# Reciprocal of the denominator in a PSUM bank, one bank for the rounding constant, and a rounding-first order on VectorE

## The chip, the core and the metric

The kernel runs on one core of a Trainium2 chip. The core has five engines that run side by side and meet through semaphores only: TensorE (PE in the profile; its weight loads are PEld), VectorE (DVE), ScalarE (ACT), GpSimd (POOL) and SyncE (SP), which here issues DMAs. SBUF is the working memory. PSUM has eight banks of 128 partitions x 512 float32, and the kernel names all eight. The metric is the device time of one execution in microseconds (us), lower is better: 1075.98 us, the median of 3 runs (1075.05 to 1076.87).

## The reference

Two layers, each with a conditioner and a feed-forward part, over x of 4 batches x 512 rows x 512 channels:

```python
# conditioner: bi_wkv(r=x, k=f, v=f, w, u, time_emb)
decay = exp(-exp(w))[None, :] * (0.5 + 0.5 * tf[:, :, 0])
ek = exp(min(k, 30.0)); ekv = ek * v
# a = a * decay + ekv_t and b = b * decay + ek_t, over the rows, forward and in reverse
euk = exp(min(u + k, 30.0))
num = nf + nb - ekv + euk * v
den = df + db - ek + euk
out = sigmoid(r) * (num / max(den, 1e-08)) * (0.8 + 0.2 * tf)

# layer 0, feed-forward: every operand goes through an 8-bit block format
scales = max(max_abs(blocks of 32) / 448, 1e-30)
q = (blocks / scales).astype(float8_e4m3fn).astype(float32) * scales
h = silu(q(y) @ q(gate_w).T) * (q(y) @ q(up_w).T)
x = x + q(h) @ q(down_w).T

# layer 1, feed-forward: 8 experts of rank 128, the top 2 by a router
x = x + sum_e combine[:, e] * (y @ Wa[e] @ Wb[e])
```

## The kernel before

The 8-bit rounding is the centre of layer 0. What has to be rounded comes in 128 units of 128 x 512 float32: 48 "w" units (pieces of the three weight matrices), 16 "y" units (tiles of the conditioner's output, the input of the gate and up products) and 64 "h" units (tiles of silu(gate) * up). A written order, UNITS, says which unit is handled in which step, and every engine runs its own loop over the steps u. The w units are in the first 64 steps, mixed with the y tiles of batch 0 and every fourth step an h unit; from then on there are h and y units only.

One unit passes through the engines like this, and each line of it is a step's work on one engine:

- VectorE, step u: `largest` (L1032, greatest magnitude of each block of 32; for an h unit `product`, L1021, makes the unit first out of ps_up and silu), `scales` (L1040, 128x16), `inverses` (L1045, 128x16).
- GpSimd, step u: `normalise` (L546, qp = src * rinv).
- ScalarE, step u+1: `round_constant` (L702, a constant for each element in PSUM, out of qp).
- VectorE, step u+2: `round_up` (L1008, qp = max(constant, LEAST) + qp) and `round_off` (L1014, qp = max(constant, LEAST) - qp). The two leave the rounded value, with its sign turned. Both read the constant from its bank, and L1014 needs the result of L1008.
- GpSimd, step u+2: `dequantise` (L552, qp = qp * scale). For a w unit PE transposes qp (L1317) and ScalarE writes the halves (L681, L687); for y and h units ScalarE writes the high half (L695), GpSimd the rest (L557), and SP transposes both with a DMA into yT or hT, which PE reads.

In a step VectorE's order is: round_up of unit u-2, then `product` and `round_off` and `largest` for an h unit, or `largest` and `round_off` for a w or y unit, then scales, cond_min of the conditioner where there is one (L962), inverses, and the rest of the conditioner's work. The constant of unit u lies in ps_o[2 + u % 2], so ScalarE may write that of unit u once round_off of unit u-2 is done (semaphore s_nq).

The conditioner works on chunks of 128 channels of one batch: 32 of them (8 conditioner passes j, 4 chunks c each). Its stages are spread over the steps by the tables in COND: transposes on PE, exponentials on ScalarE (L654, L655), cond_min (L962) and four scans on VectorE (L921, L931, L937, L948), the products L945 and L953, two products on GpSimd (L564, L570), the reciprocal on ScalarE as exp(-ln(den)) in three passes over the tile rd (`inverse_of`: L659, L661, L663), and `quotient` on VectorE: L968 and L971 read rd and refine the reciprocal, L976 makes y. For chunks of batches of layer 0 L983 stands ahead of them. Passes 0 to 5 (24 chunks) lie in the unit steps, passes 6 and 7 (8 chunks) in the expert part of layer 1.

The unit steps are followed by the expert part, where PE writes all four ps_o banks (L1378); ahead of it PE waits for the last round_off.

## Time and profile before

| | |
|---|---|
| median of 3 runs | 1075.98 us (1075.05 to 1076.87) |
| profiled execution | 1074.68 us, of which the span is 1073.0 us |
| busy: PE, DVE, POOL, ACT | 844.1, 863.8, 614.8, 579.2 us (79, 81, 57, 54% of the span) |
| L1008 and L1014 (round_up, round_off) | 128 each, 85.7 and 87.0 us, 669 and 680 ns each |
| L1040 (scales, 128x16) | 128, 54.7 us, 427 ns each |
| L546, L552, L557 (POOL) | 128, 128, 80; 1369, 1068, 1632 ns each |
| POOL waits ahead of L552 for L1014 | 231.8 us |
| chain that ended last | DVE 30%, PE 28%, issue 17%, POOL 12%, ACT 11% |
| mean granted PE clock | 0.939 |

The chain is the work that ended last, followed back from the end, step by step, to what released it. No engine holds it alone. "issue" is time for which the chain shows an engine waiting with no releaser of its own; for an engine that works strictly in its written order it mostly means that what it waited for was queued behind other work. The kernel has four stretches that are read apart below: 0 to 100 us (first weight units and the first conditioner pass), 100 to 340 us (weight units between products), 340 to 820 us (h and y units, products), 820 to 1073 us (experts).

### The profile page before, as it was taken

What the parts mean: (1) busy time and instruction counts of PE and PEld (TensorE: products, weight loads), DVE (VectorE), ACT (ScalarE), POOL (GpSimd) and SP (SyncE); (2) the same over time, 40 slices, a digit from 0 to 9 for tenths busy, and PEclk for the clock granted to TensorE, in tenths of its full rate; (3) what the DMA queues carried; (4) which work ended last, traced back from release to release, by engine and by line L of the source; (5) the groups of instructions that cost most, each with busy time, mean ns of one, the idle gap of its engine ahead of it and who ended that gap; (6) DMA issues with size and microseconds to landing.
All of it is one profiled execution on the core that took longest, in us unless ns stands there. A gap on an engine that the chain in (4) does not pass through costs nothing.

```text
span 1073.0 us, 11872 instructions
## 1 busy us (share of the span) xinstructions
PE 844.1 (79%) x3920; PEld 416.5 (39%) x3920; DVE 863.8 (81%) x1250; ACT 579.2 (54%) x883; POOL 614.8 (57%) x467
## 2 busy tenths in 40 slices
PE   1323658677677999988999988999967877879998
PEld 0111324333333444444444443445423533534554
DVE  5788697988988998998999999897893877978221
ACT  5645556474747565665565656654543644554321
POOL 3343776766666776676667777657462463463421
PEclk9999978798979999999999999999988989889999
DMA  5002322121330125212241224121365012001011
GB/s 187 30 30 78 79 69 70 50 69 54 74 118 20 30 79 157 53 37 60 55 132 40 59 62 104 32 60 30 59 196 165 2 40 78 1 1 40 1 40 40
DMA packets 113453, 69.22 MB, mean 65 GB/s; under 512 B 89072, under 2 KB 93168, under 8 KB 112752
## 3 DMA queue, kind: packets, MB, share of 16 engines
q1 hardware_dynamic: 107616, 63.22, 21.3%
q10 hardware_dynamic: 5776, 5.24, 1.6%
q8 instruction: 31, 0.51, 0.2%
q14 instruction: 30, 0.25, 0.1%
HBM read 39.08 MB, written 8.39 MB: 44 GB/s over the span
## 4 chain that ended last, share of the span: by engine, by line
DVE 30%; PE 28%; issue 17%; POOL 12%; ACT 11%; DMA 2%; SPq 0%; DVEq 0%; ACTq 0%; POOLq 0%
PE ps_gate L1234 8%; PE ps_up L1234 6%; PE ps_o L1378 5%; POOL qp L546 4%; PE ps_o L1234 4%; POOL qp L552 3%; POOL split L557 3%; DVE fwd_n L931 2%; DVE scale L1040 2%; DVE amax L1032 2%; DVE qp L1008 2%; DVE src L1021 2%; DVE fwd_d L921 2%; DVE eku L937 2%; DVE ekv L948 1%
## 5 line engine op out<-in xcount | busy, mean ns | idle before, releaser
L552 POOL TENSOR_TENSOR qp<-qp,scale 128x512 f32<-128x512 f32 x128 | 136.7, 1068 | 232.8 <-DVE qp L1014 231.8
L1234 PE MATMUL ps_gate<-wg,yT 128*128 128x512 f16 x768 | 194.8, 408 | 16.1 <-ACT silu L710 15.5
L546 POOL TENSOR_TENSOR qp<-src,rinv 128x512 f32<-128x512 f32 x128 | 175.3, 1369 | 52.0 <-DVE rinv L1045 52.0
L1234 PE MATMUL ps_o<-wd,hx 128*128 128x512 f16 x768 | 183.6, 391 | 12.0 <-DMA hx<-split 12.0
L1234 PE MATMUL ps_up<-wu,yT 128*128 128x512 f16 x768 | 181.2, 387 | 9.3 <-DVE src L1021 8.9
L695 ACT ACTIVATE split<-qp 128x512 f16<-128x512 f32 x80 | 50.4, 630 | 171.7 <-POOL qp L552 171.6
L557 POOL TENSOR_TENSOR split<-qp,split 128x512 f16<-128x512 f32 x80 | 130.6, 1632 | 11.3 <-ACT split L695 11.3
L1234 PEld LDWEIGHTS ps_gate<-wg,yT 128*128 128x128 f16 x768 | 79.0, 105 | 116.9 <-issue 24.8
L1234 PEld LDWEIGHTS ps_o<-wd,hx 128*128 128x128 f16 x768 | 76.5, 100 | 104.6 <-DMA hx<-split 13.7
L1234 PEld LDWEIGHTS ps_up<-wu,yT 128*128 128x128 f16 x768 | 75.7, 100 | 102.3 <-DVE src L1021 12.7
L574 POOL TENSOR_TENSOR wd<-qp,wd 128x512 f16<-128x512 f32 x32 | 44.5, 1391 | 117.6 <-ACT wd L765 117.6
L1032 DVE TENSOR_REDUCE amax<-src 128x16 f32<-128x512 f32 x128 | 86.4, 675 | 18.1 <-ACT src L717 18.1
L1008 DVE SCALAR_TENSOR_TENSOR qp<-ps_o,qp 128x512 f32<-128x512 f32 x128 | 85.7, 669 | 17.9 <-ACT ps_o L702 17.6
L1378 PE MATMUL ps_o<-wu,wd 128*128 128x512 f16 x384 | 91.4, 390 | 0.0
L1014 DVE SCALAR_TENSOR_TENSOR qp<-ps_o,qp 128x512 f32<-128x512 f32 x128 | 87.0, 680 | 0.1
L702 ACT ACTIVATE ps_o<-qp 128x512 f32<-128x512 f32 x128 | 76.1, 594 | 17.2 <-DVE wg L1056 7.3
L1317 PE MATMUL ps_t<-ident,qp 128*128 128x128 f32 x104 | 23.0, 361 | 58.3 <-POOL qp L552 57.4
L1021 DVE SCALAR_TENSOR_TENSOR src<-ps_up,silu 128x512 f32<-128x512 f32 x64 | 43.6, 681 | 18.7 <-PE ps_up L1234 12.5
L846 ACT ACT_TABLE_LOAD x45 | 57.7, 1283 | 0.8
L1040 DVE TENSOR_SCALAR scale<-amax 128x16 f32<-128x16 f32 x128 | 54.7, 427 | 2.3
L1378 PEld LDWEIGHTS ps_o<-wu,wd 128*128 128x128 f16 x384 | 38.7, 101 | 42.0 <-issue 4.8
L765 ACT ACTIVATE wd<-qp 128x512 f16<-128x512 f32 x32 | 20.1, 627 | 57.4 <-DVE qp L1125 57.4
(198 smaller groups left out, 1493.7 us busy)
## 6 DMA issues: line engine op xcount, KB each, us to landing
f_nat<-in_fside_BxSxS_dram SPq DMA_DIRECT2D x6, 1024.0 KB, 6.3
src<-in_L_ffn_gate_w_dram SPq DMA_DIRECT2D x16, 256.0 KB, 2.7
x_nat<-in_x_dram SPq DMA_DIRECT2D x4, 1024.0 KB, 8.3
x_res<-in_x_dram SPq DMA_DIRECT2D x16, 256.0 KB, 2.7
src<-in_L_ffn_up_w_dram SPq DMA_DIRECT2D x16, 256.0 KB, 2.6
src<-in_L_ffn_down_w_dram SPq DMA_DIRECT2D x16, 256.0 KB, 3.1
x_dram<-x_res SPq DMA_DIRECT2D x16, 256.0 KB, 2.6
x_nat<-x_dram SPq DMA_DIRECT2D x3, 1024.0 KB, 5.2
```

The lines of the kernel that those rows point to most:

```text
L546: nc.gpsimd.tensor_tensor(blocks(qp[:, u % 4, :]), blocks(src[:, u % 4, :]), spread(rinv[:, u % 4, :]), ALU.mult).then_inc(s_qp, 1)
L552: nc.gpsimd.tensor_tensor(at, at, spread(scale[:, u % 4, :]), ALU.mult).then_inc(s_deq, 1)
L557: nc.gpsimd.tensor_tensor(split[:, n % 3, 1, :], qp[:, u % 4, :], split[:, n % 3, 0, :], ALU.subtract).then_inc(s_lo, 1)
L702: nc.scalar.activation(constant_of(u), qp[:, u % 4, :], ACT.Abs, scale=1.0 / DOWN20 - 1.0).then_inc(s_rc, 1)
L846: nc.scalar.preload_act_table_set("natural_log_exp_and_others")
L1008: v.scalar_tensor_tensor(out=q, in0=constant_of(u), scalar=LEAST, in1=q, op0=ALU.max, op1=ALU.add).then_inc(s_qt, 1)
L1014: v.scalar_tensor_tensor(out=q, in0=constant_of(u), scalar=LEAST, in1=q, op0=ALU.max, op1=ALU.subtract).then_inc(s_nq, 1)
L1021: v.scalar_tensor_tensor(out=src[:, u % 4, :], in0=ps_up[:, :], scalar=-(2.0 ** (KH - KY - KW)), in1=silu[:, g % 2, :], op0=ALU.mult, op1= ...
L1032: v.tensor_reduce(amax[:, u % 2, :], blocks(src[:, u % 4, :]), AX.X, ALU.max, apply_absolute_value=True).then_inc(s_amax, 1)
L1040: v.tensor_scalar(scale[:, u % 4, :], amax[:, u % 2, :], 1.0 / (FP8_MAX * DOWN20), EPS * 2.0 ** power / DOWN20, ALU.mult, ALU.max).then_in ...
L1234: ins = t.matmul(bank_, lhs(a, k), rhs(c, k), start=first and k == 0 and n == 0, stop=last and k == nk - 1 and n == 2)
L1378: ins = t.matmul(ps_o[i][:, :], mT[:, a, e % 4, P * i:P * i + P], wb[:, c, e, :], start=e == 0 and n == 0, stop=e == NE - 1 and n == 2)
```

## The change

Three things, in one diff. For the 24 chunks of passes 0 to 5 the three passes of the reciprocal write the bank ps_o[3] in place of the SBUF tile rd, and `quotient` reads it there; the other 8 chunks keep rd. The rounding constant has the bank ps_o[2] alone, so ScalarE's round_constant of unit u waits for round_off of unit u-1. And VectorE does round_up and round_off one behind the other at the start of a step, then product, largest, scales and inverses, with cond_min behind inverses. PE gets one more wait ahead of the expert part, for the last chunk's quotient of pass 5.

```diff
--- before.py
+++ after.py
@@ -297,6 +297,10 @@
         ps_gate, ps_up, ps_t, ps_m = bank("ps_gate"), bank("ps_up"), bank("ps_t"), bank("ps_m")
         ps_turn = (ps_t, ps_m)
         ps_o = [bank(f"ps_o{i}") for i in range(NT)]
+
+        def inverse_at(j):
+
+            return ps_o[3] if j // KC < NB + 2 else rd
 
 
         s_const = sem("s_const")
@@ -393,7 +397,7 @@
 
         def constant_of(u):
 
-            return ps_o[2 + u % 2][:, :]
+            return ps_o[2][:, :]
 
         def turn(task):
 
@@ -656,11 +660,11 @@
 
             def inverse_of(j, e):
 
-                nc.scalar.activation(rd[:, :], e, ACT.Relu, bias=tiny[:, 0:1]).then_inc(s_ln, 1)
+                nc.scalar.activation(inverse_at(j)[:, :], e, ACT.Relu, bias=tiny[:, 0:1]).then_inc(s_ln, 1)
                 act.wait_ge(s_ln, j * NLN + 1)
-                nc.scalar.activation(rd[:, :], rd[:, :], ACT.Ln, bias=tiny[:, 1:2]).then_inc(s_ln, 1)
+                nc.scalar.activation(inverse_at(j)[:, :], inverse_at(j)[:, :], ACT.Ln, bias=tiny[:, 1:2]).then_inc(s_ln, 1)
                 act.wait_ge(s_ln, j * NLN + 2)
-                nc.scalar.activation(rd[:, :], rd[:, :], ACT.Exp, scale=-1.0).then_inc(s_rd, 1)
+                nc.scalar.activation(inverse_at(j)[:, :], inverse_at(j)[:, :], ACT.Exp, scale=-1.0).then_inc(s_rd, 1)
 
             def cond_ln(j, c):
                 act.wait_ge(s_cd, j * NCD + 4)
@@ -697,8 +701,8 @@
             def round_constant(u):
 
                 act.wait_ge(s_qp, u + 1)
-                if u >= 2:
-                    act.wait_ge(s_nq, u - 1)
+                if u:
+                    act.wait_ge(s_nq, u)
                 nc.scalar.activation(constant_of(u), qp[:, u % 4, :], ACT.Abs, scale=1.0 / DOWN20 - 1.0).then_inc(s_rc, 1)
 
             def silu_of(unit):
@@ -965,10 +969,10 @@
 
                 e = chunk_buffers(j, c)[0]
                 dve.wait_ge(s_rd, j + 1)
-                v.scalar_tensor_tensor(out=e, in0=e, scalar=1e-8, in1=rd[:, :],
+                v.scalar_tensor_tensor(out=e, in0=e, scalar=1e-8, in1=inverse_at(j)[:, :],
                                        op0=ALU.max, op1=ALU.mult).then_inc(s_ce, 1)
                 dve.wait_ge(s_ce, at)
-                v.scalar_tensor_tensor(out=e, in0=e, scalar=2.0, in1=rd[:, :],
+                v.scalar_tensor_tensor(out=e, in0=e, scalar=2.0, in1=inverse_at(j)[:, :],
                                        op0=ALU.subtract, op1=ALU.mult).then_inc(s_ce, 1)
                 dve.wait_ge(s_ce, at + 1)
                 if c == 0:
@@ -1176,21 +1180,16 @@
                 live = HALF <= u < NU + HALF
                 if live:
                     round_up(u - HALF)
+                    round_off(u - HALF)
                 if u < NU and unit[0] == "h":
                     product(u, unit)
-                if u < NU and unit[0] != "h":
+                if u < NU:
                     largest(u, unit, loads)
-                if live:
-                    round_off(u - HALF)
-                if unit[0] == "h":
-                    largest(u, unit, loads)
-                if u < NU:
                     scales(u, unit)
+                    inverses(u)
                 if u in COND["a1"]:
                     j, c = COND["a1"][u]
                     cond_min(j * KC + c, c)
-                if u < NU:
-                    inverses(u)
                 if u in SUMS:
                     sum_x1(SUMS[u])
                 if u in COND["b"]:
@@ -1451,6 +1450,7 @@
                     first(0, 1)
             pe.wait_ge(s_wlo, 8)
             pe.wait_ge(s_nq, NU)
+            pe.wait_ge(s_ce, (NB + 2) * KC * NCE)
             for g in range(NB * NE):
                 expert_step(g)
             second(NB - 1, NE - 1)
```

No instruction is added or taken away; each line below has moved by four lines or so in the changed file. On VectorE, the step of a weight unit (the rounding of unit 32, an h unit whose constant is in ps_o2; src is the new unit's data, amax, scale and rinv its 16 block values), before:

```order
L1008 SCALAR_TENSOR_TENSOR qp<-ps_o2,qp 128x512
L1032 TENSOR_REDUCE amax<-src 128x16
L1014 SCALAR_TENSOR_TENSOR qp<-ps_o2,qp 128x512
L1040 TENSOR_SCALAR scale<-amax 128x16
L1045 RECIPROCAL rinv<-scale 128x16
```

and now:

```order
L1012 SCALAR_TENSOR_TENSOR qp<-ps_o2,qp 128x512
L1018 SCALAR_TENSOR_TENSOR qp<-ps_o2,qp 128x512
L1036 TENSOR_REDUCE amax<-src 128x16
L1044 TENSOR_SCALAR scale<-amax 128x16
L1049 RECIPROCAL rinv<-scale 128x16
```

round_off has moved from behind the TENSOR_REDUCE to right behind round_up; the RECIPROCAL still comes last.

On VectorE, the step of an h unit in which a chunk of the conditioner ends (th, num, eku and y_two are the conditioner's tiles, rd or ps_o3 holds the reciprocal), before:

```order
L1008 SCALAR_TENSOR_TENSOR qp<-ps_o3,qp 128x512
L1021 SCALAR_TENSOR_TENSOR src<-ps_up,silu 128x512
L1014 SCALAR_TENSOR_TENSOR qp<-ps_o3,qp 128x512
L1032 TENSOR_REDUCE amax<-src 128x16
L1040 TENSOR_SCALAR scale<-amax 128x16
L1045 RECIPROCAL rinv<-scale 128x16
L983 SCALAR_TENSOR_TENSOR num<-th,num 128x512
L968 SCALAR_TENSOR_TENSOR eku<-eku,rd 128x512
L971 SCALAR_TENSOR_TENSOR eku<-eku,rd 128x512
L976 SCALAR_TENSOR_TENSOR y_two<-num,ncb,eku 128x512
```

and now:

```order
L1012 SCALAR_TENSOR_TENSOR qp<-ps_o2,qp 128x512
L1018 SCALAR_TENSOR_TENSOR qp<-ps_o2,qp 128x512
L1025 SCALAR_TENSOR_TENSOR src<-ps_up,silu 128x512
L1036 TENSOR_REDUCE amax<-src 128x16
L1044 TENSOR_SCALAR scale<-amax 128x16
L1049 RECIPROCAL rinv<-scale 128x16
L987 SCALAR_TENSOR_TENSOR num<-th,num 128x512
L972 SCALAR_TENSOR_TENSOR eku<-eku,ps_o3 128x512
L975 SCALAR_TENSOR_TENSOR eku<-eku,ps_o3 128x512
L980 SCALAR_TENSOR_TENSOR y_two<-num,ncb,eku 128x512
```

round_off stands ahead of the product from ps_up, the constant of this unit is in ps_o2 and no longer in ps_o3, and the two instructions of the quotient read ps_o3 as their second operand.

## Rows read from the trace of the kernel before

**Rows 1.** Busy time by stretch: start and end, length, then each engine's.
```profile
0.00:100.00 100.00, 22.22 (x76) 13.82 (x76) 77.67 (x107) 53.96 (x82) 37.11 (x37) 1.00 0.26 87
100.00:340.00 240.00, 169.51 (x737) 83.40 (x738) 202.33 (x351) 136.71 (x230) 160.10 (x138) 0.87 0.25 66
340.00:820.00 480.00, 436.72 (x2035) 203.09 (x2034) 432.88 (x580) 275.69 (x405) 321.17 (x227) 0.97 0.29 75
820.00:1073.00 253.00, 215.69 (x1076) 116.17 (x1074) 150.87 (x214) 112.87 (x167) 96.38 (x66) 0.92 0.10 35
```

**Rows 2.** Timeline of DVE in a weight unit's step: start us, length us, instruction.
```profile
203.90 0.63 DVE L1008 SCALAR_TENSOR_TENSOR qp<-ps_o,qp 128x512 f32<-128x512 f32 x1
204.44 0.67 DVE L1032 TENSOR_REDUCE amax<-src 128x16 f32<-128x512 f32 x1
205.03 0.68 DVE L1014 SCALAR_TENSOR_TENSOR qp<-ps_o,qp 128x512 f32<-128x512 f32 x1
205.63 0.17 DVE L1040 TENSOR_SCALAR scale<-amax 128x16 f32<-128x16 f32 x1
205.83 0.25 DVE L1045 RECIPROCAL rinv<-scale 128x16 f32<-128x16 f32 x1
```

**Rows 3.** Timeline of DVE at the last unit, with nothing between the two.
```profile
811.20 0.68 DVE L1008 SCALAR_TENSOR_TENSOR qp<-ps_o,qp 128x512 f32<-128x512 f32 x1
811.92 0.69 DVE L1014 SCALAR_TENSOR_TENSOR qp<-ps_o,qp 128x512 f32<-128x512 f32 x1
```

**Rows 4.** Timeline of DVE and POOL in an h unit's step with a quotient.
```profile
522.41 0.68 DVE L1032 TENSOR_REDUCE amax<-src 128x16 f32<-128x512 f32 x1
522.57 1.05 POOL L552 TENSOR_TENSOR qp<-qp,scale 128x512 f32<-128x512 f32 x1 [2.90 <-DVE qp L1014]
523.12 0.53 DVE L1040 TENSOR_SCALAR scale<-amax 128x16 f32<-128x16 f32 x1
...
523.68 0.25 DVE L1045 RECIPROCAL rinv<-scale 128x16 f32<-128x16 f32 x1
...
523.86 0.63 DVE L983 SCALAR_TENSOR_TENSOR num<-th,num 128x512 f32<-128x512 f32 x1
...
524.02 1.36 POOL L546 TENSOR_TENSOR qp<-src,rinv 128x512 f32<-128x512 f32 x1 [0.40 <-DVE rinv L1045]
...
524.40 1.53 DVE L968 SCALAR_TENSOR_TENSOR eku<-eku,rd 128x512 f32<-128x512 f32 x1
...
525.34 1.60 POOL L557 TENSOR_TENSOR split<-qp,split 128x512 f16<-128x512 f32 x1
...
525.96 1.53 DVE L971 SCALAR_TENSOR_TENSOR eku<-eku,rd 128x512 f32<-128x512 f32 x1
...
527.53 0.75 DVE L976 SCALAR_TENSOR_TENSOR y_two<-num,ncb,eku 128x512 f32<-128x512 f32 x1
...
528.20 0.68 DVE L1008 SCALAR_TENSOR_TENSOR qp<-ps_o,qp 128x512 f32<-128x512 f32 x1
```

**Rows 5.** Line L968: all of it (min/median/max ns), then its busy time from 340 us.
```profile
L968 DVE SCALAR_TENSOR_TENSOR eku<-eku,rd x24: 627/1527/1644, 34.4 to 798.2; 128x512 f32<-128x512 f32 x24
...
340.00:820.00 480.00, 19.04 (x16) 0.97 0.29 75
```

**Rows 6.** Line L1040 from 100 to 340 us: min/median/max ns.
```profile
L1040 DVE TENSOR_SCALAR scale<-amax x56: 163/166/1196, 100.0 to 335.4; 128x16 f32<-128x16 f32 x56
```

**Rows 7.** Timeline of DVE and ACT in the first conditioner pass.
```profile
69.71 0.68 DVE L1008 SCALAR_TENSOR_TENSOR qp<-ps_o,qp 128x512 f32<-128x512 f32 x1
70.14 0.59 ACT L702 ACTIVATE ps_o<-qp 128x512 f32<-128x512 f32 x1
...
74.61 0.69 DVE L962 TENSOR_SCALAR eku<-eku 128x1024 f32<-128x1024 f32 x1 [2.94 <-ACT eku L655]
...
80.72 1.21 DVE L921 TENSOR_TENSOR_SCAN fwd_d<-dec,eku 128x512 f32<-128x512 f32 x1
```

**Rows 8.** Waits of PE from 340 to 660 us: total, times, longest.
```profile
PE ps_gate L1234 <- ACT silu L710: 13.9, 11, 2.1
```

## Prediction

> **What bounds the kernel now.** I read the table by stretch first, then timelines of single steps, then the waits. The reader is to see in the table [rows 1] that the four stretches have different limits. Up to 100 us VectorE is busy 78 of 100 us and waits in each chunk for ScalarE. From 100 to 340 us VectorE is busy 202.3 of 240 us, 84%, and PE 169.5. From 340 to 820 us two engines share the limit: PE 436.7 of 480 us (91%), VectorE 432.9 (90%). From 820 us on the experts run, and nothing that the change touches lies there, since their eight chunks keep rd. So the change is worth what it does to VectorE's step in the second and third stretch, as far as PE, POOL and ScalarE do not hold the step anyway. The instructions are the same in number; their neighbours differ, and so does the memory that two of them read.
>
> **The steps of VectorE.** The sums below are gaps from start to start.
>
> *Weight and y units.* Before, a step takes .54 (L1008 to L1032), .59 (to L1014), .60 (to L1040), .20 (to L1045) [rows 2] and .18 from L1045 to what follows [rows 4]: 2.11 us. L1014 stands between the maximum and the scale, so L1040 starts as soon as L1014 is through, ahead of POOL, and takes .17. Now L1014 follows L1008 directly. That pair is seen once, at the last unit: .72 from start to start [rows 3], where independent neighbours take .60. Then .60 to L1032, then .71 from L1032 to L1040, as wherever the two are neighbours [rows 4]. L1040 now comes 1.31 us behind the start of L1014. POOL's L552 starts .76 behind it (L1014 ends at .68, and L552 at 522.57 stands .16 behind the next start) and takes 1.05, up to 1.81. An L1040 that meets it is held until it ends: at 523.12 it took .53 and ended with L552 [rows 4]. So L1040 to L1045 takes .56 in place of .20. Sum now: .72+.60+.71+.56+.18 = 2.77, **.66 us more**. This holds for the steps whose L1040 was short before: 35 of the 56 from 100 to 340 us (by the timeline; their median is 166 ns [rows 6]) and 7 later. In the 12 other weight and y steps (8 and 4) it was held already, and only the .12 of the pair is added.
>
> *h units.* Before: .60 three times (L1008, L1021, L1014, L1032), .71, .56, .18 = 3.25. Now L1008 to L1014 .72, L1014 to L1021 .60, L1021 to L1032 .71 (neighbours that need each other), .71, and then L1040 starts 2.02 behind L1014, when L552 is over: .20, .18. Sum 3.12, **.13 less**. 13 of these steps lie in the second stretch, 51 in the third.
>
> *Quotient.* The page of before shows the price that goes. L968 takes 627 ns at least and 1527 in the middle over its 24 runs, and 19.0 us in 16 runs from 340 us on, 1.19 each [rows 5]. In the step of the rows it waits for L546 and takes 1.53; L557 is then held by it (1.60), and L971 waits for L557 (1.53) [rows 4]. L1008 and L1014, which take one operand from PSUM, stay at .63 to .69 in every row [rows 2 to 4]. With the reciprocal in a bank I give L968 and L971 .72 each. Then: L983 523.86, L968 +.54, L971 +.72, L976 at 525.84. L557 runs from 525.34 unhindered to about 526.4, so L976, which still has two SBUF operands, waits for it and ends at about 527.0; L1008 comes at 527.1 in place of 528.20: 1.1 us. The bounds are 0 (the chunks whose L968 and L971 met no one) and 1.7 (L976 free too: .54+.72+.72+.67 = 2.65 for 4.34). I take 1.0, near the worked step; 4 chunks in each of the first two stretches, 16 in the third.
>
> The Trainium skill, "SBUF — State Buffer", Who interferes with whom, says that a VectorE instruction with two SBUF inputs contends with a GpSimd instruction that reads SBUF, while one with a single SBUF input outside the two-port modes does not. The trace agrees with both halves (1.53 against .68 [rows 4]). Against the change speaks "VectorE: DVE Perf Modes", The TRN2 errata: PSUM to SBUF costs 120 + N cycles and SBUF to SBUF 58 + N, 65 ns more at 0.96 GHz; for two instructions in 24 chunks that is an estimated 3 us. The rows show L1008 at .68 beside an unhindered .63, so .05, and by either the quotient still gains. The same page, The DRAIN you can't avoid, says that the semaphore between two VectorE instructions costs nothing extra; then the .12 of the pair would not be there. The rows have .72 against .60, and I go by them.
>
> *Clamp behind the inverse.* 24 steps get L1045 ahead of L962; L1045 is then a dependent neighbour of L1040: some .12 more on VectorE, but GpSimd gets rinv about .5 us earlier. 16 of them in the third stretch: +1.9.
>
> **The sums.** Second stretch, VectorE's own time: 35 x .66 + 8 x .12 - 13 x .13 - 4 x 1.0 = 23.1 + 1.0 - 1.7 - 4.0 = **+18.4 us**. Third: 7 x .66 + 4 x .12 - 51 x .13 - 16 x 1.0 + 1.9 = 4.6 + .5 - 6.6 - 16.0 + 1.9 = **-15.6 us**.
>
> How much of it the path takes. *Second stretch:* 37.7 of 240 us of VectorE are idle, and much of the rest is passed while POOL or PE holds the chain (a transposed weight, a cold product). I let half through, +9. Against it round_off now ends .47 earlier in the step (.72 for 1.19 behind L1008), and where the chain leaves VectorE there, for L552 and PE, that is gained: some 13 groups of three weight units, 13 x .47 = 6, of which I take 5. Net **+4**, bounds 0 and +18.4. *Third stretch:* VectorE and PE alternate on the path. PE idles 43.3 us in it, and in its first two thirds 13.9 us, 11 times, for ScalarE's silu [rows 8]. silu is queued behind L695, which waits for L552 and so for L1014, which now comes .48 earlier and does not stand behind the product's wait for PE. I let two thirds of the 15.6 through: **-10**, bounds 0 and -24 (over half of PE's idle time).
>
> *One bank.* ScalarE's L702 of unit u now waits for round_off of u-1. In h steps this costs nothing: behind L702 stands L695, which waits for the same round_off and 1.05 of L552 more, and .59 of L702 fits in. In the first conditioner pass it costs. L702 at 70.14 runs while its new releaser has not begun: L1008 is at 69.71 [rows 7], so L1014 would end at 71.1. There and in the L702 before it ScalarE loses some 2 us on the way to the exponentials, for which L962 waits at 74.61 [rows 7]. From L962 to L921 it is 6.11 us now [rows 7]; with L968 and L971 unhindered, and L546 no longer behind the clamp, I work out 3.9. So -2.2 and +2.0 per chunk: **0** for the first stretch, bounds -4 and +6. The wait that PE gets ahead of the experts costs nothing: the last quotient of pass 5 is over before the last h unit is rounded at 811.92 [rows 3].
>
> Total: 0 + 4 - 10 + 0 = **-6 us**. Against its own execution: the span of 1073.0 gives 1067, and 1074.68 gives 1068.7. The median of the runs is 1.3 above that execution: **1070 us**.
>
> **The rivals.**
> 1. *The weight steps pay in full (slower).* The mechanism is L1040 behind L552: once VectorE has the weight stretch to itself, its 18.4 us all reach the end, the third stretch gives back less, since PE at 91% takes over (-5 for -10), and the first pass loses 1. 1076 + 18.4 - 5 + 1 = 1090 at the full price, 1084 at two thirds. It decides from the point at which the second stretch loses over 10 us more than the third gains less. For it: 84% busy, and weight steps in rows of three without idle time. Against: the waits of DVE there, and the earlier round_off.
> 2. *Nothing moves.* The gain in the third stretch is eaten by PE and the loss in the second by waits that are there anyway: +2 and -3, 1075.
> 3. *One bank makes ScalarE late.* ScalarE can no longer run a step ahead; where it carries three table loads in a step, L1008 waits for its constant: 1080. For it: the row at 70.14. Against: in h steps L695 waits for the same event.
> 4. *PE's waits go altogether.* Each shift of L1014 pays twice, through silu and through hT: -24 + 4, 1056.
>
> **How the numbers follow.** The forecast's own case, 1060 to 1073: 51%. Rival 1: 24%. Rival 2: 13%. Rival 3: 6%. Rival 4: 6%. What a measurement can tell from no change is .2%, 2.2 us. Faster by more than that: .51 + .06, 57%; within it rival 2, 13%; slower .24 + .06, 30%. The range that leaves two in ten out reaches from 1056 to 1085.
>
> **What would show it.** In the changed profile: the middle of the two lines that now read ps_o[3] near .69, against 1.53; L976 held more often than in [rows 4]; L1040 up in weight steps to .5 and down in h steps to .17; weight steps of 2.7 to 2.8 where 2.1 was the least; GpSimd's L546 and L557 shorter than 1369 and 1632 ns. PE's idle time from 340 to 820 us should fall from 43 to some 33 us, and the end of the weight units come 4 us later. The prediction is wrong if the two lines stay over 1 us, if the weight stretch grows by over 12 us, or if the third stretch is as long as before with VectorE less busy: then PE held it.

## The result, and the profile after

The changed kernel takes 1048.82 us (median of 4 runs, 1046.16 to 1051.78), the kernel before 1075.93 beside it (1075.05 to 1076.87): 0.975 of it, with a 95% interval of 0.972 to 0.978, or 27 us less. The forecast was 1070.0, 6 us less, with a range from 1056 to 1085. So the direction was right and the size was not: the gain is over four times the forecast's, and the time lies below the range. The profiled execution took 1051.78 us, with a span of 1050.0; it is 3.0 above its median, and that of before was 1.3 below, so the two traces differ by 23.0 us and not by 27.

The page of after, first the busy time of each engine, then its chain, then the group of round_off's main reader (idle time ahead of it in the last part of the row):

```profile
PE 837.5 (80%) x3920; PEld 415.7 (40%) x3920; DVE 849.0 (81%) x1250; ACT 583.6 (56%) x883; POOL 608.6 (58%) x467
...
PE 39%; DVE 35%; ACT 9%; issue 9%; POOL 4%; DMA 2%; SPq 0%; DVEq 0%; ACTq 0%; POOLq 0%
...
L556 POOL TENSOR_TENSOR qp<-qp,scale 128x512 f32<-128x512 f32 x128 | 134.7, 1052 | 169.8 <-DVE qp L1018 169.8
```

VectorE is busy 14.8 us less than before and PE 6.6 us less; the span is 23.0 shorter. So VectorE is also idle 8.2 us less, and PE 16.4. The chain holds 74% of PE and VectorE, where the chain of before held 58%, and "issue" fell from 17% to 9%. GpSimd waits 169.8 us for round_off, 62.0 less than before.

To see where the time went, each kernel is cut at its own units, since the same unit comes at another time in each: the largest values (L1032 before, L1036 after) of unit 16, 64, 114 and 127. The columns are those of [rows 1]. Before:

```profile
0.00:124.40 124.40, 36.12 (x131) 21.19 (x131) 90.67 (x137) 65.21 (x101) 51.49 (x51) 1.00 0.25 79
124.40:325.50 201.10, 144.49 (x623) 70.19 (x624) 178.74 (x307) 115.26 (x195) 137.07 (x119) 0.85 0.27 74
325.50:676.30 350.80, 318.94 (x1495) 148.48 (x1494) 326.44 (x434) 213.23 (x317) 246.93 (x174) 0.98 0.26 68
676.30:796.70 120.40, 115.53 (x551) 55.00 (x549) 103.61 (x145) 65.66 (x96) 74.52 (x51) 0.97 0.28 65
796.70:1073.00 276.30, 229.07 (x1126) 121.63 (x1124) 164.29 (x231) 119.85 (x176) 104.75 (x73) 0.91 0.14 47
```

And after:

```profile
0.00:120.30 120.30, 38.35 (x136) 21.69 (x137) 87.58 (x138) 65.89 (x102) 50.28 (x52) 1.00 0.26 81
120.30:320.20 199.90, 141.49 (x626) 69.65 (x625) 185.69 (x307) 116.05 (x195) 136.37 (x119) 0.85 0.27 74
320.20:652.10 331.90, 311.13 (x1487) 146.70 (x1486) 312.96 (x433) 215.68 (x316) 245.28 (x175) 0.99 0.27 72
652.10:771.80 119.70, 114.25 (x554) 55.08 (x552) 99.78 (x145) 65.87 (x96) 73.23 (x52) 0.99 0.25 66
771.80:1050.00 278.20, 232.30 (x1124) 122.60 (x1122) 163.04 (x230) 120.09 (x177) 103.49 (x73) 0.90 0.15 47
```

The reader is to see three things. The first stretch is 4.1 us shorter. The weight stretch (units 16 to 64) is 1.2 shorter although VectorE is busy 7.0 us longer in it. And units 64 to 114, h units for the most part, give 18.9 of the 23.0 us. There VectorE is busy 13.5 us less, and the stretch shrinks by more than that. The last stretch holds the experts, where nothing was changed. It also holds what differs from one execution of this kernel to the next: in a second trace of the changed kernel the first four stretches are within .1 us of these, and the experts take 274.9 us in place of 278.2.

The same step as in [rows 4], in the changed kernel (timeline of DVE, POOL and ACT):

```profile
501.41 0.68 DVE L1012 SCALAR_TENSOR_TENSOR qp<-ps_o,qp 128x512 f32<-128x512 f32 x1
502.12 0.69 DVE L1018 SCALAR_TENSOR_TENSOR qp<-ps_o,qp 128x512 f32<-128x512 f32 x1
502.89 1.05 POOL L556 TENSOR_TENSOR qp<-qp,scale 128x512 f32<-128x512 f32 x1 [1.96 <-DVE qp L1018]
...
503.28 0.69 DVE L1025 SCALAR_TENSOR_TENSOR src<-ps_up,silu 128x512 f32<-128x512 f32 x1 [0.47 <-PE ps_up L1233]
...
505.11 0.63 DVE L987 SCALAR_TENSOR_TENSOR num<-th,num 128x512 f32<-128x512 f32 x1
...
505.65 0.68 DVE L972 SCALAR_TENSOR_TENSOR eku<-eku,ps_o 128x512 f32<-128x512 f32 x1
...
506.36 0.69 DVE L975 SCALAR_TENSOR_TENSOR eku<-eku,ps_o 128x512 f32<-128x512 f32 x1
...
506.60 1.16 POOL L561 TENSOR_TENSOR split<-qp,split 128x512 f16<-128x512 f32 x1
...
507.08 1.22 DVE L980 SCALAR_TENSOR_TENSOR y_two<-num,ncb,eku 128x512 f32<-128x512 f32 x1
...
508.23 0.68 DVE L1012 SCALAR_TENSOR_TENSOR qp<-ps_o,qp 128x512 f32<-128x512 f32 x1
```

From L987 to the next L1012 it is 3.12 us, for 4.34 before: the quotient gains 1.22. L972 and L975 take .68 and .69 beside GpSimd, where L968 and L971 took 1.53. And L556 starts at 502.89, right behind round_off and ahead of the product at 503.28, for which VectorE still waits for PE.

### The profile page after: what moved, and what is told of

Its sections match the earlier page's. It is cut to its first block, busy times and chain, and to the rows that moved or that the text cites. A ratio compares the mean times of both kernels' runs of the same rounds, so it can differ in the third digit from the quotient of the medians.

```text
span 1050.0 us, 11873 instructions
## 1 busy us (share of the span) xinstructions
PE 837.5 (80%) x3920; PEld 415.7 (40%) x3920; DVE 849.0 (81%) x1250; ACT 583.6 (56%) x883; POOL 608.6 (58%) x467
## 3 DMA queue, kind: packets, MB, share of 16 engines
q1 hardware_dynamic: 107616, 63.22, 21.7%
## 4 chain that ended last, share of the span: by engine, by line
PE 39%; DVE 35%; ACT 9%; issue 9%; POOL 4%; DMA 2%; SPq 0%; DVEq 0%; ACTq 0%; POOLq 0%
PE ps_gate L1233 11%; PE ps_up L1233 10%; PE ps_o L1233 7%; PE ps_o L1377 6%; DVE amax L1036 4%; DVE qp L1012 3%; DVE eku L941 2%; DVE fwd_d L925 2%; DVE ekv L952 2%; DVE scale L1044 2%; DVE fwd_n L935 2%; DVE y_two L980 2%; DVE src L1025 2%; POOL qp L550 2%; POOL qp L556 1%
## 5 line engine op out<-in xcount | busy, mean ns | idle before, releaser
L556 POOL TENSOR_TENSOR qp<-qp,scale 128x512 f32<-128x512 f32 x128 | 134.7, 1052 | 169.8 <-DVE qp L1018 169.8
L550 POOL TENSOR_TENSOR qp<-src,rinv 128x512 f32<-128x512 f32 x128 | 162.5, 1270 | 86.8 <-DVE rinv L1049 86.8
L1233 PE MATMUL ps_o<-wd,hx 128*128 128x512 f16 x768 | 181.4, 387 | 14.9 <-DMA hx<-split 14.9
L1233 PE MATMUL ps_gate<-wg,yT 128*128 128x512 f16 x768 | 189.6, 400 | 4.6 <-ACT silu L714 4.6
L561 POOL TENSOR_TENSOR split<-qp,split 128x512 f16<-128x512 f32 x80 | 134.0, 1675 | 8.3 <-ACT split L699 8.3
L1233 PEld LDWEIGHTS ps_up<-wu,yT 128*128 128x128 f16 x768 | 75.4, 99 | 101.9 <-DVE src L1025 13.3
L1036 DVE TENSOR_REDUCE amax<-src 128x16 f32<-128x512 f32 x128 | 87.2, 682 | 14.5 <-ACT src L721 12.2
L1012 DVE SCALAR_TENSOR_TENSOR qp<-ps_o,qp 128x512 f32<-128x512 f32 x128 | 84.9, 663 | 6.4 <-ACT ps_o L706 6.3
L1025 DVE SCALAR_TENSOR_TENSOR src<-ps_up,silu 128x512 f32<-128x512 f32 x64 | 43.7, 683 | 13.3 <-PE ps_up L1233 13.3
L1044 DVE TENSOR_SCALAR scale<-amax 128x16 f32<-128x16 f32 x128 | 46.2, 361 | 4.4
```

The costliest lines, as they stand in the source:

```text
L550: nc.gpsimd.tensor_tensor(blocks(qp[:, u % 4, :]), blocks(src[:, u % 4, :]), spread(rinv[:, u % 4, :]), ALU.mult).then_inc(s_qp, 1)
L556: nc.gpsimd.tensor_tensor(at, at, spread(scale[:, u % 4, :]), ALU.mult).then_inc(s_deq, 1)
L561: nc.gpsimd.tensor_tensor(split[:, n % 3, 1, :], qp[:, u % 4, :], split[:, n % 3, 0, :], ALU.subtract).then_inc(s_lo, 1)
L1012: v.scalar_tensor_tensor(out=q, in0=constant_of(u), scalar=LEAST, in1=q, op0=ALU.max, op1=ALU.add).then_inc(s_qt, 1)
L1025: v.scalar_tensor_tensor(out=src[:, u % 4, :], in0=ps_up[:, :], scalar=-(2.0 ** (KH - KY - KW)), in1=silu[:, g % 2, :], op0=ALU.mult, op1= ...
L1036: v.tensor_reduce(amax[:, u % 2, :], blocks(src[:, u % 4, :]), AX.X, ALU.max, apply_absolute_value=True).then_inc(s_amax, 1)
```

## The experiments

The 95% intervals are those of the ratio to the kernel before, which ran beside each group on the same chip (1075.6 to 1076.7 us). "Stretches" are the first one, units 16 to 64, and units 64 to 114, cut as above.

| kernel | us | ratio [95%] | stretches |
|---|---|---|---|
| before (first profile) | 1075.93 | 1 | 124.4, 201.1, 350.8 |
| new order alone | 1064.23 | 0.9891 [0.9865, 0.9918] | 118.3, 201.4, 346.2 |
| one bank alone | 1082.63 | 1.0061 [1.0041, 1.0081] | 131.2, 199.8, 350.9 |
| one bank, new order | 1067.90 | 0.9928 [0.9904, 0.9951] | 123.6, 201.5, 343.5 |
| one bank, reciprocal in PSUM, old order | 1070.51 | 0.9957 [0.9937, 0.9976] | 127.0, 200.6, 342.4 |
| changed, again | 1049.21 | 0.9745 [0.9711, 0.9780] | 120.2, 199.9, 332.0 |
| changed, w and y steps old | 1054.47 | 0.9783 [0.9753, 0.9812] | 123.3, 198.4, 335.0 |
| changed, h steps old | 1065.22 | 0.9883 [0.9833, 0.9932] | 118.9, 201.7, 343.5 |
| changed, clamp first | 1051.95 | 0.9762 [0.9736, 0.9787] | 122.4, 198.3, 330.5 |
| changed, two banks for units 0 to 15 | 1046.60 | 0.9721 [0.9696, 0.9745] | 117.6, 197.5, 331.7 |
| changed, y from PSUM | 1047.63 | 0.9718 [0.9676, 0.9761] | 120.6, 200.3, 331.4 |
| changed, both of these | 1040.66 | 0.9663 [0.9629, 0.9697] | 112.6, 201.7, 329.6 |

### The parts of the change alone

**The new order alone**, on the kernel before, with two banks and rd in SBUF:

```diff
                 if live:
                     round_up(u - HALF)
+                    round_off(u - HALF)
                 if u < NU and unit[0] == "h":
                     product(u, unit)
-                if u < NU and unit[0] != "h":
-                    largest(u, unit, loads)
-                if live:
-                    round_off(u - HALF)
...
                 if u < NU:
+                    largest(u, unit, loads)
                     scales(u, unit)
+                    inverses(u)
```

> Only VectorE's new order (both roundings first, inverses ahead of the clamp); the reciprocal stays in the SBUF tile and the constant keeps two banks. Theory 'order' (the earlier end of the rounding, which releases GpSimd's rescale, ScalarE's split and silu, is the larger part of the 27 us): 16 to 22 us faster than before. Theory 'port' (the held quotient instructions were the larger part): 4 to 10 us faster. A third one, that the new order costs in weight steps what it gains in h steps: within 3 us of before.

It gains 11.4 us against the 1075.58 beside it; of the 9.1 us between the two spans 6.1 lie in the first stretch and 4.6 in units 64 to 114, and the weight stretch stays as it was, though VectorE is busy 8.7 us longer in it (187.4 for 178.7). The gain lies between the two theories, above the 4 to 10 of one and below the 16 to 22 of the other.

**One bank alone**, in the old order:

```diff
-            return ps_o[2 + u % 2][:, :]
+            return ps_o[2][:, :]
...
-                if u >= 2:
-                    act.wait_ge(s_nq, u - 1)
+                if u:
+                    act.wait_ge(s_nq, u)
```

> Only the constant's second bank is taken away; order and reciprocal as before. Theory 'free' (ScalarE has its split queued behind the constant and would wait for the same rounding): within 2 us of before. Theory 'late': 5 to 12 us slower, most of it up to 340 us, where no split follows.

It costs 7.0 us, as the theory 'late' had it (5 to 12), all of it in the first stretch (+6.8). The place is the one that the prediction named [rows 7]: the constant waits for round_off, the exponentials stand behind the constant in ScalarE's order, and L962 waits 5.00 us for them in place of 2.94 (timeline of DVE with one bank):

```profile
81.29 0.69 DVE L962 TENSOR_SCALAR eku<-eku 128x1024 f32<-128x1024 f32 x1 [5.00 <-ACT eku L655]
```

**One bank and the new order**, rd in SBUF: both edits above together.

> One bank and the new order, the reciprocal in the SBUF tile: the change without its PSUM reciprocal. Its distance to the changed kernel is the price of the reciprocal's place beside the new order. Theory 'port': 16 to 20 us slower than the changed kernel, the two quotient lines back at 1.5 us and their sum of busy time up by 25 us or more. Theory 'order': at most 8 us slower than the changed kernel.

1067.90, 7.7 less than before, where the sum of the two is -4.3. That a round_off that ends earlier frees the one bank earlier would explain the difference, but the intervals are wide enough to hold it. The changed kernel is 19.1 us below this one, and that is what the PSUM operand is worth in the new order, as the theory 'port' had it (16 to 20).

**One bank and the reciprocal in PSUM, old order**: the changed kernel with the order of before.

```diff
                     round_up(u - HALF)
-                    round_off(u - HALF)
                 if u < NU and unit[0] == "h":
                     product(u, unit)
...
+                if live:
+                    round_off(u - HALF)
```

> Reciprocal in PSUM bank ps_o[3] and the one-bank constant, VectorE in the old order. Theory 'port': 16 to 22 us faster than before. Theory 'order': 4 to 10 us faster. If one bank with the old order makes ScalarE late (round_off comes behind the product there, which waits for PE): no gain, or slower than before by up to 5 us.

1070.51, 5.1 below the kernel before (theory 'order' had 4 to 10), and 12.1 below one bank alone. So the PSUM operand gains 12 us in the old order and 19 in the new one. Put the other way: the order gains 11.4 alone and 21.7 with the operand in PSUM. The parts help each other: by 7 us where one bank is in all four kernels, by 11 where all is counted from the kernel before (-11.4 and -5.1 against -27.1). Each of these four times has an interval of 2 to 3 us to either side, so by an estimate from them the 7 is known to some 5. The units 64 to 114 show how (window rows; the fourth time is VectorE's busy time). First the new order alone, then, in the other fence, the PSUM operand in the old order:

```profile
319.70:665.90 346.20, 317.42 (x1489) 147.82 (x1488) 326.39 (x434) 214.07 (x317) 250.43 (x175) 0.98 0.27 69
```

```profile
327.60:670.00 342.40, 314.81 (x1495) 147.68 (x1494) 312.16 (x434) 214.40 (x317) 240.52 (x174) 0.99 0.27 69
```

Two pairs differ in the operand alone. In the old order (from one bank alone to the second of these) VectorE's busy time falls by 14.4 us (326.5 to 312.2) and the stretch by 8.5. In the new order (from one bank with the new order to the changed kernel) it falls by 13.3 (326.2 to 313.0) and the stretch by 11.6. So in these traces, one for each kernel, the new order passes on 87% of what VectorE saves, and the old one some 60% (of these 8.5 us some 3 are TensorE's clock, see the third stretch below). What becomes of the other 40% is in the timeline of the old order with the PSUM operand:

```profile
410.18 0.68 DVE L1012 SCALAR_TENSOR_TENSOR qp<-ps_o,qp 128x512 f32<-128x512 f32 x1
...
411.61 0.69 DVE L1025 SCALAR_TENSOR_TENSOR src<-ps_up,silu 128x512 f32<-128x512 f32 x1 [0.75 <-PE ps_up L1238]
...
412.22 0.68 DVE L1018 SCALAR_TENSOR_TENSOR qp<-ps_o,qp 128x512 f32<-128x512 f32 x1
...
412.98 1.05 POOL L556 TENSOR_TENSOR qp<-qp,scale 128x512 f32<-128x512 f32 x1 [3.27 <-DVE qp L1018]
```

and in its waits from unit 64 to 114 (in all, times, longest):

```profile
PE ps_gate L1238 <- ACT silu L714: 12.7, 10, 2.8
DVE src L1025 <- PE ps_up L1238: 8.8, 8, 2.7
```

VectorE arrives earlier at the product, waits there for PE, and round_off stands behind it: it ends 2.72 us behind the start of L1012. GpSimd waits for it (3.27 us), ScalarE's split behind GpSimd, and ScalarE's silu behind the split, for which PE then waits (12.7 us in all). In the changed kernel round_off ends 1.40 us behind that start, ahead of the product and its wait (502.12 + .69 - 501.41 above). Its waits in units 64 to 114:

```profile
DVE src L1025 <- PE ps_up L1233: 5.7, 8, 1.6
...
PE ps_gate L1233 <- ACT silu L714: 4.6, 6, 1.1
```

PE's wait for silu was 15.5 us there before, and is 4.6.

### Parts of the order

**The weight and y steps in the old order**, all else as changed:

```diff
                     round_up(u - HALF)
-                    round_off(u - HALF)
+                    if unit[0] not in ("w", "y"):
+                        round_off(u - HALF)
...
                     largest(u, unit, loads)
+                if live and unit[0] in ("w", "y"):
+                    round_off(u - HALF)
```

> The changed kernel, but in weight and y steps round_off stands behind the maximum again (h steps keep the new order, inverses stay ahead of the clamp). If the .66 us that a weight step now takes more on VectorE were on the path in part, as my sum had it: 4 to 9 us faster than the changed kernel. If they are taken from idle time, and the earlier round_off is what pays: 1 to 5 us slower.

1054.47: putting these steps back costs 5.7 us by the medians, 4 by the ratios, and the intervals overlap; the theory that the earlier round_off pays had 1 to 5. The trace is plainer: unit 127 comes 4.5 us later (776.3 us for 771.8), where the two traces of the changed kernel differ by less than .1. By stretch it is +3.0, -1.5 and +3.1, and in the second of them VectorE is busy 5.3 us less. So the .66 us more of VectorE's own time in each such step is not what the step costs the kernel.

**The h steps in the old order**, with round_off behind the product:

```diff
-                    round_off(u - HALF)
+                    if unit[0] != "h":
+                        round_off(u - HALF)
                 if u < NU and unit[0] == "h":
                     product(u, unit)
+                if live and unit[0] == "h":
+                    round_off(u - HALF)
```

> The changed kernel, but in h steps round_off stands behind the product again. Theory 'order': 10 us or more slower than the changed kernel, since silu and the transposes of h hang on it. Theory 'port': 2 to 6 us slower.

1065.22, 16 us more than the changed kernel by the medians and 14 by the ratios, with an interval of 5 us to either side; theory 'order' had 10 or more. Of the 17.7 us between the two spans 11.6 lie in units 64 to 114 (343.5 for 331.9). Its two waits there are up again, and are those of the old order:

```profile
DVE src L1025 <- PE ps_up L1236: 11.5, 10, 2.4
PE ps_gate L1236 <- ACT silu L714: 9.0, 7, 2.0
```

This one line of the order, which moves no work from one engine to another, is worth about half of the whole gain. Not all of it is waiting: L1044 is held by L556 again, 530 ns in the middle for 175 from unit 64 to 127, and VectorE is busy 5.4 us longer in units 64 to 114 (318.4 for 313.0).

**The clamp ahead of the inverses**, as before the change:

```diff
                     scales(u, unit)
-                    inverses(u)
                 if u in COND["a1"]:
...
                     cond_min(j * KC + c, c)
+                if u < NU:
+                    inverses(u)
```

> The changed kernel, but the clamp stands ahead of the inverses again, in the 24 steps that have one. If rinv half a microsecond to three microseconds earlier (first conditioner pass) is worth something: 2 to 6 us slower than the changed kernel, most of it before 130 us. Otherwise within 1 us.

1051.95, with an interval (0.9736 to 0.9787) that holds the changed kernel's ratio of 0.9749: no difference that can be measured. Yet the trace shows what the clamp's place does to VectorE. With the clamp first it is busy 4.9 us less in units 64 to 114 (308.1 for 313.0), and the stretch is 1.4 shorter. Most of the 4.9 is the scan behind, fwd_d (all 24, min/median/max; the kernel before, then the new order alone, then this run):

```profile
L921 DVE TENSOR_TENSOR_SCAN fwd_d<-dec,eku x24: 1173/1211/1906, 16.0 to 765.7; 128x512 f32<-128x512 f32 x24
```

```profile
L921 DVE TENSOR_TENSOR_SCAN fwd_d<-dec,eku x24: 1218/1944/1947, 16.1 to 754.6; 128x512 f32<-128x512 f32 x24
```

```profile
L925 DVE TENSOR_TENSOR_SCAN fwd_d<-dec,eku x24: 1171/1182/2277, 16.3 to 741.5; 128x512 f32<-128x512 f32 x24
```

With the clamp behind the inverses the scan takes 1944 ns in the middle whether the reciprocal lies in SBUF (the new order alone) or in PSUM (1942 in the changed kernel).

### The changed kernel again, and what it left

**The changed kernel once more**, so that the next three have it beside them.

> The changed kernel once more, beside the three that start from it: 1046 to 1052 us.

1049.21, as the first time.

**Two constant banks for units 0 to 15.** Bank ps_o[1] is free until the first down products, and so can take the odd units' constants:

```diff
-            return ps_o[2][:, :]
+            return (ps_o[1] if u < 16 and u % 2 else ps_o[2])[:, :]
...
-                if u:
+                if u > 16:
                     act.wait_ge(s_nq, u)
+                elif u >= 2:
+                    act.wait_ge(s_nq, u - 1)
...
+                if g == 1:
+                    pe.wait_ge(s_nq, 16)
```

> The changed kernel with two banks for the constant of units 0 to 15 (ps_o[1] for the odd ones, which the down products do not need before then), one bank from unit 16 on. one_bank was 7 us longer than before, all of it up to the 16th unit; with the new order one bank still cost some 5 us there. Theory 'ScalarE cannot run ahead in the first conditioner pass': 3 to 6 us faster than the changed kernel, all of it ahead of unit 16. If the changed kernel has that already hidden behind its shorter quotient: within 1.5 us.

1046.60, 2.6 below the control (the changed kernel again), a little under the 3 to 6 of the theory; the intervals overlap, so by time alone this is unclear. In its trace the first stretch is 2.6 shorter, and unit 127 comes 5.6 us earlier (766.2 us for 771.8).

**The y line reads the second step of the quotient from PSUM.** L975 writes ps_o[3] in place of eku, and the product behind it has one SBUF operand less:

```diff
-                v.scalar_tensor_tensor(out=e, in0=e, scalar=2.0, in1=inverse_at(j)[:, :],
+                refined = inverse_at(j)[:, :] if j // KC < NB + 2 else e
+                v.scalar_tensor_tensor(out=refined, in0=e, scalar=2.0, in1=inverse_at(j)[:, :],
...
-                                              in1=e, op0=ALU.mult, op1=ALU.mult)
+                                              in1=refined, op0=ALU.mult, op1=ALU.mult)
```

> The changed kernel, with the second step of the quotient writing ps_o[3] in place of eku, so that the line that makes y has one SBUF operand too. Its middle is 1218 ns in the changed kernel. Theory 'port': that falls to .7 or .75 us in all 24 and the kernel gains 4 to 9 us. If PE holds the third stretch by now: its 24 instructions get shorter, but the kernel stays within 2 us.

The line is freed altogether, 748 ns in every one of its 24 runs (min/median/max):

```profile
L981 DVE SCALAR_TENSOR_TENSOR y_two<-num,ncb,ps_o x24: 748/748/749, 36.6 to 772.5; 128x512 f32<-128x512 f32 x24
```

where the changed kernel has

```profile
L980 DVE SCALAR_TENSOR_TENSOR y_two<-num,ncb,eku x24: 751/1218/1665, 36.7 to 774.4; 128x512 f32<-128x512 f32 x24
```

Yet the time is 1047.63, which can't be told from the control, as expected for the case that PE holds the stretch. Unit 127 comes 1.9 us earlier (769.9). In units 64 to 114 VectorE is busy 4.5 us less (308.5 for 313.0) and the stretch is .5 shorter; VectorE waits 8.9 us for PE's up product in place of 5.7:

```profile
320.80:652.20 331.40, 311.83 (x1488) 146.85 (x1487) 308.46 (x433) 215.29 (x316) 244.18 (x174) 0.99 0.27 71
```

```profile
DVE src L1026 <- PE ps_up L1234: 8.9, 8, 2.5
```

So in the changed kernel little of the time taken from VectorE there is passed on any more: .5 of 4.5 us here, 1.4 of 4.9 with the clamp first. That PE, busy 311 of 332 us, has become the limit fits this; no run takes work from PE to show it.

**Both edits together.**

> two_early and y_from_psum together. They act in different stretches, so their gains add up: 7 to 14 us faster than the changed kernel; 2 us or less if both are hidden.

1040.66 us, 0.9663 of the kernel before, and 8.5 us below the control. The intervals (0.9629 to 0.9697 and 0.9711 to 0.9780) don't meet. It is faster than both kernels of this study, 36.0 us below the kernel before. Its first stretch is 112.6 us long, 7.6 less than the control's, though either edit alone took 2.6 and nothing; its second is 1.8 longer. That ScalarE and VectorE take turns at holding each chunk there fits this, but no run takes it apart. Taken up to unit 127 the edits nearly add up: 5.6 and 1.9 us alone, 8.5 together (763.3 for 771.8).

## Why the prediction missed

**The prices of the instructions held.** A weight step after the change (timeline of DVE and POOL):

```profile
208.19 0.68 DVE L1012 SCALAR_TENSOR_TENSOR qp<-ps_o,qp 128x512 f32<-128x512 f32 x1
...
208.90 0.69 DVE L1018 SCALAR_TENSOR_TENSOR qp<-ps_o,qp 128x512 f32<-128x512 f32 x1
209.51 0.67 DVE L1036 TENSOR_REDUCE amax<-src 128x16 f32<-128x512 f32 x1
209.67 1.05 POOL L556 TENSOR_TENSOR qp<-qp,scale 128x512 f32<-128x512 f32 x1 [0.82 <-DVE qp L1018]
...
210.22 0.53 DVE L1044 TENSOR_SCALAR scale<-amax 128x16 f32<-128x16 f32 x1
210.78 0.25 DVE L1049 RECIPROCAL rinv<-scale 128x16 f32<-128x16 f32 x1
210.95 0.63 DVE L1012 SCALAR_TENSOR_TENSOR qp<-ps_o,qp 128x512 f32<-128x512 f32 x1
```

It is 2.76 us from L1012 to L1012, and 2.77 was worked out. L1044 meets L556 and takes .53, as forecast, and so do 30 of the 56 between 97 and 336 us, with .45 us or more, where the median was 166 ns [rows 6]:

```profile
L1044 DVE TENSOR_SCALAR scale<-amax x56: 174/528/944, 99.1 to 335.1; 128x16 f32<-128x16 f32 x56
```

In the h steps it went down, as forecast: from unit 64 to 127 its 63 runs take 18.1 us in place of 33.6, with 175 ns in the middle for 530.

The quotient gained 1.22 in the step of [rows 4], where 1.1 was worked out and 1.0 taken. The PSUM operand itself (min/median/max), and beside it the eight chunks among the experts, which keep rd:

```profile
L975 DVE SCALAR_TENSOR_TENSOR eku<-eku,ps_o x24: 686/687/689, 36.0 to 773.6; 128x512 f32<-128x512 f32 x24
L975 DVE SCALAR_TENSOR_TENSOR wu<-wu,rd x8: 691/1637/1642, 823.9 to 959.4; 128x512 f32<-128x512 f32 x8
```

So L975 is never held by GpSimd where its operand is in PSUM, and still is where it is in SBUF. The Trainium skill, "SBUF — State Buffer", Who interferes with whom, says that only the port pair shared by the two engines contends; the trace agrees, 1.53 against .69. The .05 us that the prediction read from L1008 as the price of a PSUM operand is not one: L1008 reads its constant from PSUM in the row with .63 as well as in those with .68. L972 with its operand in PSUM takes 627 ns at least, as L968 did with it in SBUF [rows 5], so no run here shows a price for PSUM. Part of the contention moves on, to the y line: 1218 ns in the middle (L980 above) for 752 before, and 1214 with the PSUM operand in the old order. The scan is longer too, but for another reason, the clamp's place, which was priced at .12 us a chunk: 4.6 us over 16 chunks is what the scan alone takes more from unit 64 on (28.3 for 23.7), where +1.9 stood for the clamp.

GpSimd's first product became shorter, 1369 to 1270 ns, and L557, now L561, did not (1632 to 1675), against the forecast. In all, from unit 64 on, VectorE's busy time fell by 13.5 + 3.8 = 17.3 us; -15.6 was forecast.

**Third stretch, the step that failed: "I let two thirds of the 15.6 through".** Units 64 to 127 took 18.9 + .7 = 19.6 us less, so the term was -20 and not -10. The 15.6 was right; what the path takes of it was not. PE shows the two halves. Its idle time fell by 10.5 us from unit 64 to 127, which is the -10 of the sum, and its busy time, which the sum left at what it was, fell by 9.1 (434.5 to 425.4).

The waits: the share of two thirds is close to what the old order gives (8.5 for 14.4). The prediction had the reason for more in its hand, that round_off no longer stands behind the product's wait for PE, but priced it as part of VectorE's saving. It is a gain of its own. In units 64 to 114 the new order is worth 4.6 us with two banks, 7.4 with one while rd is in SBUF, and 10.5 with the operand in PSUM (342.4 to 331.9), and in all three pairs VectorE's busy time stays within .9 us of what it was (326.4 and 326.4, 326.5 and 326.2, 312.2 and 313.0). With the operand in PSUM the time that VectorE saves had turned into just the wait that the order takes away, as the timeline above shows.

PE's busy time: 7.8 of the 9.1 us lie in units 64 to 114 (318.9 to 311.1), and most of them are the clock. Before, the granted clock fell there four times from the upper level of 2.4 GHz to the lower one of 1.2, for 3.4 us each (at 344.7, 361.8, 494.9 and 641.7 us), after the change once (at 638.9). Each of the five falls came in or right behind a wait of PE, of 2.1 to 3.3 us, though two waits of 2.12 and 2.25 us in the changed kernel had none. One fall of before and what PE did at it (window row, then timeline), and the one of after; twelve such matmuls take 2.75 us at the upper level:

```profile
361.80:365.20 3.40, 3.40 (x9) 1.22 (x8) 3.33 (x7) 1.09 (x2) 2.29 (x3) 0.50 0.34 77
...
337.18 2.75 PE L1234 MATMUL ps_gate<-wg,yT 128*128 128x512 f16 x12
...
361.64 4.45 PE L1234 MATMUL ps_gate<-wg,yT 128*128 128x512 f16 x12 [2.11 <-ACT silu L710]
```

```profile
639.30 4.21 PE L1233 MATMUL ps_up<-wu,yT 128*128 128x512 f16 x12 [2.66 <-DVE src L1025]
```

A fall costs some 1.7 us (4.45 for 2.75), three fewer some 5 of the 7.8. The sum had no term for that. That the falls went because those waits became shorter is read from their places; no run shows it by itself. The count differs between the runs: in these units one bank alone has four falls, the new order alone four, one bank with the new order one, the PSUM operand in the old order two. So of the 7.4 us above some 5 are the clock, of the 10.5 some 1.7, and of the 4.6 none.

PE's idle time was to fall from 43 to some 33 us, and did: it is 32.9 in this row of after, though in a stretch 20 us shorter.

```profile
340.00:800.00 460.00, 427.15 (x2026) 201.53 (x2023) 409.60 (x573) 274.36 (x399) 311.77 (x223) 0.98 0.30 78
```

**Second stretch: "I let half through, +9", and -5.** The first term was 0. Its price was a little high: from L1008 to L1045 a weight or y step between units 16 and 64 took 2.15 us in the mean, from L1012 to L1049 it takes 2.59, so .44 more where .56 stood ((23.1 + 1.0) / 43). VectorE's busy time rose by 7.0 us with the quotient's gain taken off. But the waits of VectorE in this stretch, of before and then of after, show what the .66 replaced:

```profile
DVE qp L1008 <- ACT ps_o L702: 16.3, 12, 3.1
```

```profile
DVE qp L1012 <- ACT ps_o L706: 6.0, 4, 1.8
```

VectorE had waited 16.3 us for the rounding constant, and waits 6.0. A VectorE that was busy 84% was taken for one that is on the path half of the time; it was early. The -5 for round_off's earlier end can't be seen here either: all twelve kernels have 197 to 202 us in this stretch. With the weight and y steps put back, the stretch is 1.5 us shorter for 5.3 us less of VectorE, and unit 127 comes 4.5 us later all the same: the new order in these steps helps, and does so outside this stretch. The weight units were to end 4 us later and ended 5.3 earlier (325.5 to 320.2).

**First stretch: 0, and -4.1 measured.** Here the order was the term that was short. One bank costs 6.8, near the 4 times 2.0 of the prediction. With one bank the new order gives -7.6 (131.2 to 123.6; -6.1 with two), and the quotient in PSUM -3.3 more (to 120.3). In the prediction's -2.2 for each chunk, -8.8 in all, stood the quotient and, of the order, only that L546 is no longer behind the clamp, which is worth 2.1 (122.4 with the clamp first). So that term was taken too large by some 3, and the rest of the order, from the earlier round_off, was not in the sum: it was costed only from 100 us on.

**Sum.** -4.1 - 1.2 - 19.6 and +1.9 for the experts, where nothing was changed, make the -23.0 of the two spans. The +1.9 is what executions differ by: the second trace of the changed kernel has 1.4 us less there than before. Against the forecast's -6 the miss is 17.0: 9.6 in the third stretch, 5.2 in the second, 4.1 in the first, and 1.9 back in the experts.

**The rivals.** Rival 1 (weight steps pay in full) is out: its price exists and falls into waits. Rival 2 is out. Rival 3 is right as a mechanism, 6.8 us, and hidden by the rest. Rival 4 (each shift pays twice, 6% and 1056) was the nearest. Of the two ways it named the waits show silu (15.5 to 4.6 us in units 64 to 114); the waits for hT did not shrink (PE waited 12.0 us for hx, the tile of hT, over the whole span before, and 14.9 after).

## What to carry to other kernels

In an engine that works in its written order, look first for an instruction on which others wait that stands behind a wait of its own; moving it ahead, with the rest of the order, was worth 11 us here at no change in work, and with it 87% in place of 60% of the time saved on that engine was passed on. Where such waits leave TensorE idle, count what its clock loses there too. So parts of a change are not to be sized one by one against the old profile: of 27 us, 7 to 11 came only from the parts together (the 7 known to some 5). And an engine's busy share says little on what an added piece costs: ask whether it comes early to a wait in those steps, since the piece is then free.

## What the runs showed of the hardware

One operand moved from SBUF to PSUM takes a two-input VectorE instruction of 128x512 f32 out of GpSimd's way altogether: 748 or 749 ns in all 24 of the y line, with 1218 in the middle while its second tensor lay in SBUF, and 686 to 689 for L975, where 1.53 us stood in [rows 4]. The eight runs of L975 whose operand stayed in SBUF took 1637 ns in the middle in the same execution. The contention moves in part to the next such instruction that GpSimd meets: the y line was at 752 ns in the middle before. Which instructions meet is set by the order as well: with the clamp behind the inverses the scan takes 1944 ns in the middle, with it ahead 1182.

TensorE's granted clock fell to its lower level in or right behind waits of 2.1 to 3.3 us in units 64 to 114, for 3.4 us at a time, and each fall cost some 1.7 us of matmuls.
